# A four-layer kernel over eight batches: the turns as one straight program, with the start of the next batch placed among the last down projections

## The edit

One block holds all nine turns, written out. Semaphores are no longer cleared: each wait adds what earlier turns have counted (`since`). There is no barrier between turns. In the last steps of a turn, each engine does part of the next turn's half A (`next_turn`). A period has seven slots; the Mamba input projections, convolution and silus lie in slots 1 to 5, and what was in slots 0 to 47 of half B comes six slots later. Some buffers and banks are moved.

```diff
-            nc.all_engine_barrier(sems_to_clear=range(first.num, last_sem.num + 1))
-        turn(True, False, None, x_src=x_in[0:1], x_next=x_in[1:2])
-        with nc.Fori(0, NB - 2) as b:
-            turn(True, True, out[0:NB - 2][bass.ds(b, 1)], x_next=x_in[2:NB][bass.ds(b, 1)])
-        turn(True, True, out[NB - 2:NB - 1])
-        turn(False, True, out[NB - 1:NB])
+        class Since:
+            def __call__(self, name):
+                return PER_A[name] * self.turn if name in PER_A else PER_B[name] * (self.turn - 1)
-        PER = 3 * H // NP
-        DECAY, SCAN, READ, SUM = 8, 9, 10, 11
-        SUMMED = 42
+        PER = 7
+        XP = 6
+        DECAY, SCAN, READ, SUM = XP + 8, XP + 9, XP + 10, XP + 11
+        SUMMED = SUM + NU - 1
-        NEXT = 31
+        NEXT = 28
 # sync
+                        if more and t in (NJ, NJ + 1):
+                            since.turn = T + 1
+                            load_wqk(t - NJ)
+                            since.turn = T
 # tensor
-                    if B:
-                        turn_y(laneB, 0)
-                    if A:
-                        turn_xn(laneA, 0)
-                        wait_xT(laneA, 0)
-                        for kind in range(4):
-                            project(0, kind)
-                        for n in range(4):
-                            values(n)
-                    if B:
-                        turn_xn(laneB, 0)
-                    if A:
-                        for n in range(4, 2 * NT):
-                            values(n)
-                    if B:
-                        for i in range(2 * NI):
-                            xz(i)
-                    if A:
-                        begin_a()
+                def begin():
+                    if B:
+                        turn_y(laneB, 0)
+                    if A:
+                        for n in range(4, 2 * NT):
+                            values(n)
+                        scores(0, 1)
+                        project(1, 0)
+                        project(1, 1)
+                        scores(0, 2)
+                        project(1, 2)
+                        project(1, 3)
+                    if B:
+                        turn_xn(laneB, 0)
+                def slot(k):
...
+                    if k in (1, 2, 4, 5):
+                        xz((1, 2, 4, 5).index(k))
+                    if k == XP:
+                        xproj()
+                def next_turn(t):
+                    if t == NJ + 1:
+                        turn_xn(laneA, 0)
+                    if t in (NJ + 2, NJ + 3):
+                        wait_xT(laneA, 0)
+                        for kind in range(2):
+                            project(0, 2 * (t - NJ - 2) + kind)
+                    if 0 <= t - NJ - 4 < 4:
+                        values(t - NJ - 4)
+                    if t == NJ + 9:
+                        scores(0, 0)
 # scalar
+                def slot(k):
...
+                    if k in (1, 2):
+                        keep_xin(k - 1)
+                    if k == 5:
+                        keep_z(0)
+                        keep_u(0)
+                        keep_u(1)
+                        keep_z(1)
+                def next_turn(t):
+                    if t == NJ + 1:
+                        keep_xT(laneA, 0)
+                    if 0 <= t - NJ - 4 < 4:
+                        keep_v(t - NJ - 4)
 # vector
+                def slot(k):
...
+                    if k == 3:
+                        conv(0)
+                        conv(1)
+                    if k == 4:
+                        conv(2)
+                        conv(3)
+                def next_turn(t):
+                    if t == NEXT:
+                        dve.wait_ge(sem["x_in_"], since("x_in_") + 16)
+                        ax[0] = ask_x(laneA, x0)
+                    if t == NEXT + 1:
+                        norm_x(laneA, x0, ax[0])
+                    if t == NJ + 2:
+                        keep_xT(laneA, 0)
+                    if t in (NJ + 4, NJ + 5):
+                        for kind in range(2):
+                            rope_term(0, 2 * (t - NJ - 4) + kind)
 # gpsimd
+                def next_turn(t):
+                    if t == NEXT:
+                        power(laneA)
+                    if t == NJ + LD - 1:
+                        rope_sum(0)
+                        rope_sum(1)
 # each of the four, in its loop over the steps
+                    for j in range(NJ + LD):
...
+                        if more:
+                            since.turn = T + 1
+                            next_turn(j)
+                            since.turn = T
```

More of the change, by code:

```diff
@@ new lines, in layers_kernel, with _, load_row, load_wqk @@
+        with nc.Block() as block:
+            @block.sync
+            def _(sp):
+                since = Since()
+                def load_row(m, c):
+                    if m == 0 and not c:
+                        sp.wait_ge(sem["rows_kept"], since("rows_kept") + 1)
+                        sp.dma_start(bc_rows, rows_out).then_inc(sem["rows_stored"], 16)
+                        sp.wait_ge(sem["rows_stored"], since("rows_stored") + 16)
+                        sp.wait_ge(sem["conv_done"], since("conv_done") + NI)
+                    if m >= 3:
+                        sp.wait_ge(sem["hc_done" if c else "dBu_done"], since("hc_done" if c else "dBu_done") + m - 2)
+                    row = (DS if c else 0) + m % DS
+                    sp.dma_start((Cs if c else Bs)[m % 3], bc_rows[row:row + 1, :].broadcast_to([P, S]))\
+                        .then_inc(sem[("C_in" if c else "B_in") + str(m % 3)], 16)
+                def slot(k):
+                    if not B:
+                        return
+                    if k == XP + 2:
+                        for m, c in ((0, 0), (0, 1), (1, 0), (1, 1), (2, 0), (2, 1)):
+                            load_row(m, c)
+                    if 3 <= k - DECAY + 2 < NU:
+                        load_row(k - DECAY + 2, 0)
+                    if 3 <= k - READ + 2 < NU:
+                        load_row(k - READ + 2, 1)
+                def load_wqk(p):
+                    if p >= 2:
+                        sp.wait_ge(sem["proj_made"], since("proj_made") + 4 * (p - 1))
+                    elif since.turn:
+                        sp.wait_ge(sem["u_made"], since("u_made") - 1 + p)
+                    h = (p + 1) % 2
+                    sp.dma_start(wqk[:, h, :, :].bitcast(F32), wqk_split[p]).then_inc(sem[f"wqk{h}"], 16)
+                def load_x():
+                    if since.turn:
+                        sp.wait_ge(sem["x0_used"], since("x0_used"))
+                        if since.turn == 1:
+                            sp.wait_ge(sem["x_in_"], 16)
+                    sp.dma_start(x0[:, :, :], x_in[since.turn:since.turn + 1].rearrange("o (t p) d -> (o p) t d", p=P))\
+                        .then_inc(sem["x_in_"], 16)
+                def load_wu(c):
+                    w = slice(c * WUCH * P, min((c + 1) * WUCH, NJ) * P)
+                    if c >= 2:
+                        sp.wait_ge(sem["u_made"], since("u_made") + WUCH * (c - 1))
+                    sp.dma_start(wu_l[:, c % 2, 0:w.stop - w.start].bitcast(F32), wu_low[:, w]).then_inc(sem["wu_low_in"], 16)
+                def load_c(j):
+                    if j > NC:
+                        sp.wait_ge(sem["hid_done"], since("hid_done") + j - NC)
+                    k = (j - 1) % NC
+                    for h in range(2):
+                        row = 2 * (j - 1) + h
+                        sp.dma_start(crow[DK * h:DK * h + DK, k, :], c_rows[row:row + 1, :].broadcast_to([DK, S]))\
+                            .then_inc(sem[f"c_in{k}"], 16)
+                def store_out():
+                    b = since.turn - 1
+                    sp.wait_ge(sem["x_out"], since("x_out") + 1)
+                    sp.dma_start(out[b:b + 1].rearrange("o (t p) d -> (o p) t d", p=P), xB[:, :, :]).then_inc(sem["out_done"], 16)
+                load_x()
+                load_wqk(0)
+                load_wqk(1)
+                for T in range(NB + 1):
+                    since.turn = T
+                    A, B, more = T < NB, T > 0, T + 1 < NB
@@ new lines, in _ @@
+                    sp.wait_ge(sem["combT_done"], since("combT_done") + 1)
+                    sp.dma_start(c_rows, combT).then_inc(sem["c_stored"], 16)
+                    sp.wait_ge(sem["c_stored"], since("c_stored") + 16)
+                    for j in range(1, NC + 1):
+                        load_c(j)
+                    for t in range(TURN, NJ + LD):
+                        c = t // WUCH + 1
+                        if t % WUCH == 0 and 2 <= c < -(-NJ // WUCH) or t == TURN:
+                            sp.wait_ge(sem["wu_low_in"], since("wu_low_in") + 16 * c)
+                            load_wu(c)
+                        if NC < t - LW + NC < NJ:
+                            load_c(t - LW + NC)
```

(192 more changed lines are left out.)

1423 lines of the change are left out of this document (641 added, 782 removed).

## The program it belongs to

```python
x = x + _layernorm(attention(_layernorm(x)))      # 16 heads of 64, rope, causal
x = x + _layernorm(moe(_layernorm(x)))            # 64 experts, 6 of them per row in 4 of 8 groups, one shared pair
x = x + _layernorm(mamba(_layernorm(x)))          # conv of 4, 256 channels, 16 states, scan over the rows
x = x + _layernorm(moe2(_layernorm(x)))           # 8 experts, squared relu
# mamba
xz = x @ W_in.T; x_in, z = split(xz)
x_conv = silu(conv(x_in) + conv_b)
dt_raw, B_ssm, C_ssm = split(x_conv @ W_xproj.T)
delta = softplus(dt_raw @ W_dt.T + b_dt)
h = exp(delta * A) * h + delta * B_ssm * x_conv   # step over the rows
y = sum(h * C_ssm) + x_conv * D
return (y * silu(z)) @ W_out.T
```

## The kernel as it stood

| | |
|---|---|
| Time, median of 3 runs | 2626.46 us (2618.67 to 2627.67) |
| The profiled execution | 2618.89 us, span 2617.1 us |
| Mean granted TensorE clock | 0.921 |
| TensorE busy | 2127.8 us, 81% |
| VectorE busy | 1738.9 us, 66% |
| ScalarE busy | 1182.9 us, 45% |
| GpSimd busy | 966.0 us, 37% |

### Profiler output for the unedited kernel

One profiled execution on the slowest core, in us unless ns is written; L12 is line 12 of the kernel. 1 busy time (PEld: TensorE's weight loads), 2 busy tenths in 40 slices (PEclk: granted clock), 3 DMA queues, 4 the chain that ended last, 5 costly groups with the idle time before them and its releaser, 6 DMA issues. The chain is left out here.

```text
span 2617.1 us, 30442 instructions
## 1 busy us (share of the span) xinstructions
PE 2127.8 (81%) x10016; PEld 1285.4 (49%) x10016; DVE 1738.9 (66%) x3010; ACT 1182.9 (45%) x2512; POOL 966.0 (37%) x717
## 2 busy tenths in 40 slices
PE   2988888797888888797888978888888988879475
PEld 1656545554545455464455545454554644556112
DVE  3525588556875589656885568764786567865594
ACT  2545355444544265363654445443653535535220
POOL 0105235251534335252452515343352533525150
PEclk9988899899998999998998989989999999989656
DMA  8105244232434335342442324343242423423260
GB/s 313 41 19 163 86 134 150 94 124 94 159 108 141 106 94 168 99 129 90 134 152 92 125 93 156 111 138 110 87 163 88 145 91 122 160 97 123 84 195 12
DMA packets 150542, 313.41 MB, mean 120 GB/s; under 512 B 19808, under 2 KB 29024, under 8 KB 149472
## 3 DMA queue, kind: packets, MB, share of 16 engines
q1 hardware_dynamic: 150368, 311.25, 36.7%
HBM read 298.98 MB, written 12.19 MB: 119 GB/s over the span
## 5 line engine op out<-in xcount | busy, mean ns | idle before, releaser
L934 ACT ACTIVATE work<-score_banks,work 128x128 f32<-128x128 f32 (+3 forms) x512 | 263.8, 525 | 422.1 <-DVE work L1220 421.9
L1127 DVE TENSOR_TENSOR_SCAN work_b<-work_b 128x512 f32<-128x512 f32 x256 | 365.9, 1430 | 54.7 <-POOL work_b L1401 37.6
L552 PE MATMUL bank<-work_b,ident_r 128*128 128x512 f32 x512 | 309.9, 690 | 110.6 <-DVE work_b L1135 109.3
L1401 POOL TENSOR_TENSOR work_b<-work_b 128x512 f32<-128x512 f32 x176 | 229.0, 1302 | 302.3 <-DVE work_b L1127 222.3
L1435 POOL TENSOR_TENSOR work<-work,work_b 128x512 f32<-128x512 f32 x168 | 232.8, 1386 | 213.3 <-ACT work_b L1014 200.9
L1220 DVE TENSOR_REDUCE work<-score_banks 128x2 f32<-128x256 f32 (+3 forms) x256 | 203.8, 816 | 105.5 <-PE score_banks L668 104.9
L1012 ACT ACTIVATE work<-score_banks 128x512 f32<-128x512 f32 x264 | 158.0, 599 | 206.7 <-PE score_banks L496 173.2
L665 PE MATMUL score_banks<-work 64*128 64x128 f32 (+3 forms) x1024 | 217.3, 503 | 11.8 <-POOL work L1410 8.7
L1317 DVE TENSOR_TENSOR work<-work 128x512 f32<-128x512 f32 x160 | 154.0, 983 | 90.2 <-DMA work<-c_rows 90.1
L901 ACT ACTIVATE work_b<-work_b,negA 128x512 f32<-128x512 f32 x256 | 185.5, 725 | 59.4 <-DVE work_b L1127 56.8
L944 ACT ACTIVATE headr<-bank 128x512 f32<-128x512 f32 x320 | 175.0, 597 | 67.4 <-PE bank L687 66.4
(11 more groups left out here) (232 smaller groups left out, 4434.7 us busy)
## 6 DMA issues: line engine op xcount, KB each, us to landing
work_b<-bc_rows SPq DMA_DIRECT2D x352, 256.0 KB, 3.7
work<-c_rows SPq DMA_DIRECT2D x512, 128.0 KB, 3.0
headr<-bc_rows SPq DMA_DIRECT2D x160, 256.0 KB, 3.5
workr<-wqk_split SPq DMA_DIRECT2D x64, 512.0 KB, 5.0
workr<-wg_low SPq DMA_DIRECT2D x24, 704.0 KB, 4.3
work<-in_wd SPq DMA_DIRECT2D x24, 704.0 KB, 4.1
workr<-wu_low SPq DMA_DIRECT2D x32, 512.0 KB, 4.6
wqk_split<-workr SPq DMA_DIRECT2D x16, 256.0 KB, 10.8
```

Of the source, the lines that this page charges most:

```text
L552: mm(bk[7][:, :], ident, hc[:, m % 2, :], start=(m % DS == 0), stop=(m % DS == DS - 1))\
L934: ac(prob[:, p % 2, j, PROB_OFF[qb]:PROB_OFF[qb] + N], score_part(p, qb, j), ACT.Exp, bias=nmax[:, c:c + 1], accum_out=rsum[:, p % 2, c:c ...
L1127: V.tensor_tensor_scan(hs[:, m % 2, :], dA[:, m % 2, :], dBu[:, m % 2, :], 0.0, ALU.mult, ALU.add)\
L1401: Q.tensor_tensor(dBu[:, m % 2, :], du[:, m // DS, :], Bs[m % 3], ALU.mult).then_inc(sem["dBu_done"], 1)
```

## Timing with the edit

Run time went up by 2.3%.

The changed kernel is slower: 2682.36 us (median of 4 runs, 2679.53 to 2690.09) against 2623.88 us (2618.67 to 2627.67) for the kernel before, a ratio of 1.0229 with a 95% interval of 1.0201 to 1.0257. That is 58 us more, outside the predicted range.

What follows compares the result with a forecast made beforehand. The seam was taken to bound the gain in each turn of about 310 us: 17 - 4.5 - 3 = 9.5 us at seven seams and 5 at the last, about 72 us off, giving 2553 us, range 2505 to 2600.

Steps and rivals of the forecast that it cites:

- the barrier: Between turns: block end, barrier and branch take about 5.1 us after the last down projection's copy, removed at eight seams.
- what lies on the seam's path: From last copy to first scores: 5.1, 3.9 and about 8 us of projections and values go, together 17 us.
- the whole forecast gain of 9.5: Per seam, at seven seams: 17 us removed less 4.5 and 3 us given back; 5 us at the last seam.
- the stretch that takes the work: Among the last down projections: some 6.7 us of new TensorE work lengthens the stretch by about 4.5 us.
- the two loads that join this stretch: Among the last down projections: two weight loads join the loads of expert rows; no time was given.
- its work is not shortened, only started earlier: Scan stretch: VectorE, busy 9.17 of 10 us, keeps its work but starts earlier; 3 us taken back there.
- The way to slower that was named: First two periods: engines wait on Mamba norm, convolution, softplus, delaying scans 15 us a turn; about 2660 us; slower 0.08.

## Afterwards

### Why the prediction was wrong

**The main cause.** The change moved the next batch's first projections, half its values and its first scores out of a place where they filled gaps of TensorE into one that the rest of the turn waits for. That move, with the reordering that goes with it, is worth about +75 us. Written out as one straight program, with the old order of work, the kernel takes 2582 us. With the next batch's start placed among the last down projections as well, it takes 2657 us. Per turn the stretch from the last silu of the gate projections to the copy of the last down projection grew from 17.3 to 24.9 us, and the first scan, which waits for that copy through the norms of half B (the last two layers, with the scan), came no earlier after it (57.5 us against 56.5). Putting the Mamba projections and convolution into periods of seven slots adds the other 25 us (2657 to 2682).

**Right: the barrier.** The prediction took about 5 us at each of eight seams, 40 us in all. With the barrier and the loop removed alone the kernel gained 43 us (2625 to 2582, 32 to 57 by the interval); the transposes now follow the copy after 0.65 us where they followed after 5.74.

**Wrong: what lies on the seam's path.** The step "from the seam's path go 5.1 us, the 3.9 us from 605.38 to 609.25, and about 8 us of projections and values" added up what stood one after the other in TensorE's timeline. Of these only the 5.1 us came back: with the barrier gone the first scan comes 56.5 us after the copy instead of 62.1. From the copy to the convolution the path goes through half B: transposes, norms, Mamba projections. Half A's first projections and first values (half A is the first two layers of the other batch in the turn) filled TensorE while half B's norms ran on VectorE and GpSimd, between the two sets of transposes at 598.24 and 608.99 in the straight program. With two thirds of the matmuls of half A's first projections and values left out, about 7 us of TensorE per turn, the straight program took 2584 us, the same as with them (2582), and its first scan stood at 56.7 us after the copy instead of 56.5. With half A's first projections and half its values moved away altogether it stood at 57.5. The wrong term is thus worth some 12 us per seam, more than the whole forecast gain of 9.5.

**Mis-sized: the stretch that takes the work.** The prediction gave 4.5 us for 6.7 us of work put into TensorE's gaps. The stretch grew by 7.6 us. The new work brought a wait of its own: its weights were issued at 599.98, behind expert rows, and TensorE stood 3.70 us for them. After that wait it ran at half clock: the first six matmuls of the projections took 2.8 us of the chain instead of 1.4 at 0.23 each, and a pair of matmuls of a down projection 1.28 instead of 0.86. From these rows I estimate 3.7 + 1.8 = 5.5 us for the late weights. With the values, whose weights are resident, before the projections, this stretch was 19.8 us instead of 25.1, 5.3 less, and the kernel took 2655 us instead of 2682. VectorE stood too, behind the rope term that needs the projection, and the weightings of the hidden rows behind it in the list stood with it, but from the end of the weight load to the copy the chain of waits is TensorE's alone. The prediction named the two loads that join this stretch and gave them no price. The Trainium skill says that VectorE's queue is strict FIFO and that matmuls start and complete in program order ("PSUM — Partial Sum Buffer", Engine vs sequencer instructions); the trace agrees, with the 2.96 us that VectorE stood before the rope term.

**Also wrong: "its work is not shortened, only started earlier".** The scan stretch did not start earlier. With seven slots the first scan came 68.2 us after the copy, against 57.5 with six, and the scans won back 5.3 us of that (103.6 against 108.9), the stage behind them 1.8: a loss of 4.3 us per turn where 3 were allowed, with 0.8 in the stages after these. That VectorE fills this stretch was right: over all the scans of the third turn it was busy 96.46 of 106 us before the change and 94.93 of 104 after it. Half A's lead of 18 us at its first pair of heads was spent by the seventh (softmax sums inverted 151.7 us after the copy in the third turn, against 148.2 before the change). That the scans, which sit in fixed slots of its periods, used it up is the likely reason; no run isolates it.

**The way to slower that was named** was half of it: scans delayed in the first two periods by the Mamba norm, convolution and softplus there. The forecast delay was 15 us, the measured one 10.7, and the seven slots that cause it cost 25 us. The larger part, the stretch before the copy, was in the sum, but with too small a number, and its counterpart, the gain on the seam's path, was not there.

**The sum as measured**, per turn, in the profiled executions: -3.8 us for the straight program (306.0 to 302.2), +9.4 for the work among the last down projections (302.2 to 311.6), +4.3 for the seven slots (311.6 to 315.9). The profiled executions of the kernel before and of the straight program lie 30 us apart (2618.89 and 2588.74) where the medians lie 43 apart, so the 3.8 us are rather too few. Of the +9.4, 7.6 us are the stretch before the copy. The first turn adds to this: with the work among its last down projections its copy came at 309.2 us instead of 294.2, of which the same stretch makes 6.2 us. The rest, about 9 us in the first turn and 1.8 in each later one, no run takes apart.

**What stays open.** In four arrangements with six slots the first scan stood at 56.5 to 57.6 us after the copy, even with the convolution 6 us earlier. In the last turn, which has no half A, it came at 41 to 43 us. So half A's work in the first two periods is part of what holds it: in the straight program about 25 of the 40 us of the chain from the convolution to the first scan are half A's. Which item holds it, no run isolates. Half A's head start did not last: its first two pairs' softmax sums were inverted 28.4 and 42.8 us after the copy with the work moved and six slots, 30.4 and 41.8 in the straight program. Two more differences go with the moved work and were not taken out alone. The kernels with work among the last down projections load ScalarE's function tables 61 times instead of 47, at 1.28 us each, because exponentials of half A now come ahead of half B's silus. With six slots one of these loads is on the chain of waits, right behind the copy; with half B's work put ahead it is not, and the first scan did not move. And the same kernels use one accumulator bank for the Mamba projections where the straight program uses two: the time from half B's transposed norm to its convolution is then 5.46 us instead of 4.20, but an earlier convolution did not move the first scan.

### What to carry to other kernels

Before work is moved out of a gap, follow the path that ends the gap: work that runs beside a longer chain of another half may cost nothing where it is, and leaving some of it out is a quick test (here 7 us of it per turn, left out, gained nothing). A stretch that ends in what the next stage waits for is a bad place to put it, above all when its inputs arrive late and the engine that ends the stretch has to wait for them (here 25.1 us against 19.8 with the work whose weights come late put last). And a change that removes a barrier and also reorders work should be measured in two parts: here the first gave 43 us and the second lost 100.

### What the runs showed of the hardware

The projections were not spared the lowered clock by being moved. In the old order they start after the seam at half clock: in the straight program they came after 1.81 us without work and followed each other at 0.43 us first, with a granted clock of 0.83 in that window. Among the last down projections TensorE had waited 3.70 us for the weights, and the first of them again followed each other at 0.43 us, then at 0.23, with 0.83 granted. These spacings belong to the two levels of the clock, 1.2 and 2.4 GHz. The Trainium skill gives 426.7 and 215.7 ns from start to start for 512 columns ("TensorE: Matmul & The Clock Gate", Wait — 56ns, not 53.3ns?); the trace agrees for the lower level, and shows 0.23 us for the upper. With the next batch's values placed before its projections TensorE did not wait for the weights, and the window with the projections had a granted clock of 1.00. The window view of that kernel (PE, PEld, DVE, ACT and POOL busy, granted clock, DMA share, GB/s) shows it:

```profile
600.00:610.00 10.00, 9.00 (x31) 5.40 (x30) 3.46 (x7) 2.39 (x4) 0.00 (x0) 1.00 0.75 219
```

Nine turns written out cost no more instruction traffic than the loop. The page of the kernel before counted 90 packets and 1.47 MB on queue 8, 84 and 0.69 on queue 14; that of the changed kernel (queue, kind: packets, MB, share) has fewer:

```profile
q8 instruction: 79, 1.29, 0.2%
q14 instruction: 75, 0.61, 0.1%
```
